# Extra context rows in rounds of three depths, and the turn of the second cross attention ahead of its scores

## The chip, the cores and the metric

The kernel runs on one core of a Trainium2 chip. TensorE does the matmuls and transposes, VectorE, ScalarE and GpSimd the work between them, and SyncE starts the DMAs. The metric is the time of one execution in microseconds (us) on the device, lower is better; of several runs the median counts.

## The reference, cut to what matters

Two decoder layers on `x` of 16 batches x 56 rows x 256 columns, each with layer norm, self attention, cross attention to a context of 16 x 1500 x 128, and a feed-forward part. The change is in the cross attention of layer 1. It attends twice with the same queries: to the first 1484 rows of the context, and to the last 16 ("extra context rows", DCA), whose keys and values have weights of their own:

```python
y_dca = y[:, -DCA:, :]                      # DCA = 16
y_main = y[:, :-DCA, :]
kv_dca = (y_dca @ Wkv_dca + bkv_dca).reshape(b, DCA, 2, H, HD)
k_dca = _ln(kv_dca[:, :, 0], kn_dca_w, kn_dca_b)
v_dca = kv_dca[:, :, 1]
q = _ln((x @ Wq + bq).reshape(b, s1, H, HD), qn_w, qn_b)
...
ctx = _attn(qT, k.transpose(0, 2, 1, 3), v.transpose(0, 2, 1, 3))
ctx_dca = _attn(qT, k_dca.transpose(0, 2, 1, 3), v_dca.transpose(0, 2, 1, 3))
ctx = ctx + DCA_WEIGHT * ctx_dca
return ctx @ Wo + bo
```

There are H = 16 heads of HD = 16 columns. Queries and keys are layer-normalised head by head.

## The kernel before

Every engine has its own instruction stream, written out by hand in the order in which it is to run; a `wait(engine, step, index)` holds the engine until the step of that name has been done for that tile, and everything behind it in the stream waits too. The kernel is a row of stages: self attention 0, cross attention 0, mixing, self attention 1, the extra context rows, cross attention 1, experts.

**Extra context rows.** The rows of `x` lie in NT = 8 tiles of R = 112 rows (two batches). A round handles a pair of them (G = 2), so there are four rounds; in round i the pair is `js` and the next pair is `after`. For each tile the work is, with the lines of the profile:

- layer norm: VectorE statistics (L1586) and aggregate (L1590), GpSimd adds epsilon and takes the power -0.5 (L2209, L2211), VectorE normalises (L1594), TensorE transposes into PSUM bank 0 (L562), ScalarE copies into `xT` (L1186)
- queries: TensorE `dca_queries` (L1032), VectorE adds the bias (L2021), ScalarE squares (L1490), VectorE sums per head (L2024), GpSimd scales and takes the power -0.5 (L2333, L2335), VectorE normalises (L2032, `dca_normal_queries`), TensorE transposes (L1040, `dca_queries_T`), ScalarE copies with weight and bias (L1497)
- masked keys: VectorE spreads the 16 keys over the heads (L2038, `dca_masked_keys`); masked queries: VectorE writes the queries for cross attention 1 into `Qall` (L2083)
- attention: scores on TensorE (L1072), largest and difference on VectorE (L1606, L1608, `less_largest`), exponential on ScalarE (L1528), transposes of the probabilities (L1082) and their copy (L1531), weighted values (L1088), reciprocal and product on VectorE (L1616, L1625, `normal_context`)
- output: `context_out` transposes (L631), ScalarE copies with the value bias (L1225, L1226), TensorE multiplies with `wo_x1`, a one-row matmul with the bias first (L570, L574, `project`), VectorE adds to `x` (L1636, `add_rows`).

In round i, `js` goes through attention and output while `after` goes through layer norm and queries. On VectorE the order is: norm of `after`, `less_largest` of `js`, bias and sums of `after`, `normal_context`, masked queries of `js`, normal queries of `after`, masked keys of `after`, `add_rows` of `js`. The first pair's norm and queries are made in the last round of self attention 1. When all rows are added, SyncE stores `x`, loads the first context parts, and cross attention 1 starts.

**Cross attention 1** (`cross_attention(1)`) goes over 16 batches x 12 context tiles in a pipeline of slots, one tile a slot: in slot u every engine works on tiles that are so many slots old. On TensorE a slot has the keys and values of a tile (L690 to L692, L743), weighted values of an old one (L777), key transposes (L752, which wait for VectorE's `normal_keys`, L1794), and scores (L761). Once a batch, in slot TURN, TensorE transposes the running maxima (`maxima_T`, seven matmuls, L811) and VectorE reduces them (`maxima`, two instructions, L1744); in the next slot TensorE spreads them to all partitions (L823), ScalarE copies them (L1348), and VectorE subtracts them from the new batch's scores (L1804). ScalarE squares the new keys (L1289) and copies the scores (L1310).

## Time and profile before

| | us |
|---|---|
| median of 3 runs | 2656.95 (2656.66 to 2662.8) |
| the profiled execution | 2656.5 |
| its span, first to last instruction | 2654.7 |
| granted TensorE clock, mean | 0.971 |
| TensorE / VectorE / GpSimd / ScalarE busy | 2444.4 / 1984.7 / 1787.5 / 1655.7 |
| extra context rows, four rounds | 1638.45 to 1713.30 |
| first keys of cross attention 1 (L690) | 1720.54 |

The busy shares tell which engine has no room left in a stage, not what a stage waits for; for that the rows of the section below are needed. Clock 1.00 is 2.4 GHz, 0.50 is 1.2 GHz.

### The profile page before, as it was taken

How to read it: one execution, taken by the hardware profiler on the slowest of the kernel's cores; microseconds unless marked ns; L12 is line 12 of the kernel's file. 1: busy time of each engine (PE TensorE's matmuls, PEld its weight loads, DVE VectorE, ACT ScalarE, POOL GpSimd, SP SyncE). 2: the span in 40 equal slices, each digit the busy share in tenths (PEclk: the TensorE clock that was granted, in tenths of full speed). 3: DMA queues.
4: the chain of work that ended last, by engine and by line, in shares of the span. 5: the costliest groups of instructions: out<-in, count | busy, mean ns of one | idle time of the engine just before them, and what ended most of it. 6: DMA issues, size and time to landing. Idle time of an engine off the chain costs nothing.

```text
span 2654.7 us, 54321 instructions
## 1 busy us (share of the span) xinstructions
PE 2444.4 (92%) x16666; PEld 1683.1 (63%) x16666; DVE 1984.7 (75%) x2994; ACT 1655.7 (62%) x4993; POOL 1787.5 (67%) x963
## 2 busy tenths in 40 slices
PE   6898999999999999999998888699999999998798
PEld 5566767777777777777775666455555555555555
DVE  4365898888888888888887466568787787877554
ACT  3334776767666676667763223279888888888411
POOL 1044798888888888888883112398888888888200
PEclk9699999999999999999999899699999999999899
DMA  4001000000000000000001200100000000000200
GB/s 146 0 32 36 13 24 18 24 22 21 23 20 23 20 24 19 25 23 20 19 10 37 74 8 1 32 21 19 19 17 19 16 19 17 19 19 2 75 4 11
DMA packets 51919, 65.82 MB, mean 25 GB/s; under 512 B 4900, under 2 KB 48360, under 8 KB 50280
## 3 DMA queue, kind: packets, MB, share of 16 engines
q1 hardware_dynamic: 51656, 62.53, 7.9%
q8 instruction: 139, 2.28, 0.4%
q14 instruction: 124, 1.02, 0.1%
HBM read 58.58 MB, written 3.93 MB: 24 GB/s over the span
## 4 chain that ended last, share of the span: by engine, by line
PE 71%; DVE 13%; issue 7%; ACT 6%; POOL 2%; DMA 1%; DVEq 1%; SPq 0%; ACTq 0%; POOLq 0%
PE PS L761 10%; PE PS L798 8%; PE PS L690 8%; PE PS L692 8%; PE PS L691 8%; PE PS L574 5%; PE PS L823 3%; PE PS L1140 3%; PE PS L777 3%; PE PS L752 2%; PE PS L903 2%; DVE big L1735 2%; DVE ssr L1695 2%; PE PS L743 2%; DVE big L1707 1%
## 5 line engine op out<-in xcount | busy, mean ns | idle before, releaser
L2245 POOL TENSOR_TENSOR rkr<-ssr,nhalf 125x16 f32<-125x16 f32 x192 | 655.3, 3428 | 100.6 <-DVE ssr L1787 100.4
L2228 POOL TENSOR_TENSOR rkr<-vek,nhalf 125x16 f32<-125x16 f32 x192 | 613.3, 3194 | 17.7 <-issue 1.8
L690 PE MATMUL PS<-w_hi,c_hi 128*125 128x512 f32 x960 | 488.9, 509 | 22.2 <-ACT mdiag L1281 7.6
L1695 DVE TENSOR_REDUCE ssr<-big 125x4 f32<-125x512 f32 x448 | 295.9, 681 | 157.2 <-ACT big L1275 154.3
L692 PE MATMUL PS<-w_hi,c_lo 128*125 128x512 f32 x960 | 380.4, 396 | 0.0
L691 PE MATMUL PS<-w_lo,c_hi 128*125 128x512 f32 x960 | 380.3, 396 | 0.0
L1275 ACT ACTIVATE big<-PS 125x512 f32<-125x512 f32 x448 | 272.8, 614 | 96.0 <-DVE ssr L1695 94.7
L761 PE MATMUL PS<-big,keyT 128*125 (+3 forms) x768 | 326.5, 548 | 0.2 <-ACT big L1310 0.2
L1281 ACT ACTIVATE xT<-PS 125x128 f32<-125x128 f32 x640 | 180.8, 282 | 232.5 <-PE PS L692 231.6
L1724 DVE TENSOR_TENSOR big<-big 125x896 f32<-125x896 f32 (+1 forms) x264 | 289.5, 1096 | 15.0 <-ACT big L1310 10.2
L1338 ACT ACTIVATE big<-big 125x896 f32<-125x896 f32 (+1 forms) x288 | 275.4, 958 | 6.2 <-DVE big L1804 5.8
L2209 POOL TENSOR_SCALAR lnve<-lnmv 112x1 f32<-112x1 f32 x42 | 9.3, 221 | 385.5 <-DVE lnmv L1590 247.8
L798 PE MATMUL PS<-big 125*128 125x448 f32 x576 | 243.7, 547 | 16.2 <-ACT big L1338 14.3
L1804 DVE TENSOR_TENSOR big<-big 125x896 f32<-125x896 f32 (+2 forms) x288 | 238.7, 832 | 24.6 <-ACT big L1348 20.0
L690 PEld LDWEIGHTS PS<-w_hi,c_hi 128*125 128x125 f32 x960 | 179.7, 187 | 112.2 <-issue 69.4
L2238 POOL TENSOR_TENSOR big<-big 125x672 f32<-125x672 f32 x132 | 227.6, 1724 | 14.5 <-ACT big L1348 14.5
L691 PEld LDWEIGHTS PS<-w_lo,c_hi 128*125 128x125 f32 x960 | 180.2, 188 | 75.0 <-issue 52.6
L692 PEld LDWEIGHTS PS<-w_hi,c_lo 128*125 128x125 f32 x960 | 178.9, 186 | 45.8
L2225 POOL TENSOR_SCALAR vek<-ssr 125x16 f32<-125x16 f32 x192 | 90.9, 473 | 136.8 <-DVE ssr L1695 135.9
L1281 ACT ACTIVATE mdiag<-PS 125x128 f32<-125x128 f32 x640 | 181.4, 283 | 0.1
L761 PEld LDWEIGHTS PS<-big,keyT 128*125 128x125 f32 (+1 forms) x768 | 129.6, 189 | 75.0 <-issue 75.0
L798 PEld LDWEIGHTS PS<-big 125*128 125x128 f32 x576 | 103.7, 189 | 99.4 <-issue 72.4
(291 smaller groups left out, 5168.1 us busy)
## 6 DMA issues: line engine op xcount, KB each, us to landing
big<-in_ctxT_dram SPq DMA_DIRECT2D x128, 187.5 KB, 2.4
big<-in_ctx_dram SPq DMA_DIRECT2D x64, 187.5 KB
big<-in_w_dram SPq DMA_DIRECT2D x1, 2560.0 KB, 9.8
big<-in_wq_x_dram SPq DMA_DIRECT2D x1, 2048.0 KB, 8.0
big<-in_wo_x_dram SPq DMA_DIRECT2D x1, 2048.0 KB, 16.9
vo_out<-vo SPq DMA_DIRECT2D x1, 2048.0 KB, 6.2
big<-in_factors_dram SPq DMA_DIRECT2D x1, 2048.0 KB, 8.8
vo<-vo_out SPq DMA_DIRECT2D x4, 448.0 KB, 3.9
```

Source lines behind the costliest of these rows:

```text
L690: pe.matmul(out, l_hi, r_hi, start=True, stop=False)
L691: pe.matmul(out, l_hi, r_lo, start=False, stop=False)
L692: return pe.matmul(out, l_lo, r_hi, start=False, stop=not more)
L761: ins = pe.matmul(PS[0:n_rows, 2 + m, 0:W], keyT[:, t % 3, m, 0:n_rows], Qall[:, b, m, :], start=True, stop=True)
L798: ins = pe.matmul(PS[:, 4 + m, 0:W], cxn[0:CR, t, :], p[0:CR, m * W:(m + 1) * W], start=(t == 0), stop=(t == CT - 1))
L1275: act.activation(sqr[0:CR, i % 2, :], PS[0:CR, key_bank(t, n), :], ACT.Square).then_inc(act_sq.sem, 1)
L1281: act.activation(scrap[h % 2][0:CR, :], PS[0:CR, key_bank(t, n), h * XD:(h + 1) * XD], ACT.Square, accum_out=ssr[0:CR, t % 2, 4 * n + h:4 ...
L1338: act.activation(p, p, ACT.Exp, scale=(XD, HD)[X] ** -0.5).then_inc(act_p.sem, 1)
L1695: dve.tensor_reduce(ssr[0:CR, t % 2, 4 * n:4 * n + 4], sqr[0:CR, (sum(SUMS[:t]) + i) % 2, :].rearrange("p (h d) -> p h d", h=4), AX.X, ALU ...
L1724: dve.tensor_tensor(Mx[0:n_rows, :], Mx[0:n_rows, :], s, ALU.max).then_inc(dve_mxr.sem, 1)
L2228: pool.tensor_tensor(rkr[0:CR, t % 6, :], vek[0:CR, t % 2, :], nhalf[0:CR, 0:H], ALU.pow)\
L2245: pool.tensor_tensor(rkr[0:n_rows, t % 6, :], ssr[0:n_rows, t % 2, :], nhalf[0:n_rows, 0:H], ALU.pow)\
```

## The change

Extra context rows. The layer norm of a pair is made two rounds ahead (statistics, rows, transposes and copies of pair i + 2 in round i; that of pair 1 in the last round of self attention). The output rows of pair i - 1 (L570, L574) are computed in round i, after the scores of pair i, and added there; they get places of their own in PSUM (`DCA_ROWS`: bank 2, and the second half of bank 0), and for that TensorE waits for the add before its layer norm transposes. VectorE's stream is put in another order, tile by tile: the masked queries, the adds and the masked keys come before `normal_context`. The rounds are written out in place of loops on VectorE, ScalarE and GpSimd. Cross attention 1: in slot TURN, `maxima_T` comes ahead of the scores on TensorE, and `maxima` ahead of the context split and the subtraction on VectorE; cross attention 0 keeps its order.

```diff
+DCA_ROWS = ((2, 0), (0, D))
@@ TensorE, cross_attention, slot
+                    if X == 1 and turn is not None:
+                        maxima_T(1, turn)
                     if spread is not None:
                         to_all_partitions(mcol, (pe_mb, X * B + spread))
...
-                    if turn is not None:
-                        maxima_T(X, turn)
+                    if X == 0 and turn is not None:
+                        maxima_T(0, turn)
@@ TensorE, last round of self attention 1
                 else:
+                    norm_T(range(G), 4 * NT)
                     dca_queries(range(G))
                 self_probabilities_T(js, NT, lambda j: (act_e, NT + j))
                 self_weighted(js, NT)
+                if not more:
+                    norm_T(range(G, 2 * G), 4 * NT)
                 context_out(js, NT, SA, wo1, None)
@@ TensorE, the four rounds
+            for i in range(NT // G):
+                js, after = pair(i), pair(i + 1)
+                if after:
+                    dca_queries(after)
+                dca_scores(js)
+                if i > 0:
+                    dca_rows(pair(i - 1))
+                dca_probabilities_T(js)
+                if pair(i + 2):
+                    if i > 0:
+                        wait(pe, dve_x, 4 * NT + js[0] - 1)
+                    norm_T(pair(i + 2), 4 * NT)
+                dca_weighted(js)
+                dca_context_T(js)
+                if after:
+                    dca_queries_T(after)
+            dca_rows(js)
@@ ScalarE, the four rounds
+            for i in range(NT // G):
+                js, after = pair(i), pair(i + 1)
+                if after:
+                    dca_query_squares(after)
                 for g, j in enumerate(js):
                     wait(act, dve_z, 2 * NT + j)
                     act.activation(DCA.Z[:, g, :], DCA.Z[:, g, :], ACT.Exp, scale=HD ** -0.5).then_inc(act_e.sem, 1)
...
+                if pair(i + 2):
+                    norm_T(pair(i + 2), 4 * NT)
                 context_out(js, 2 * NT, DCA, bvcol)
-                if more:
+                if after:
                     dca_queries_T(after)
@@ VectorE, cross_attention, slot
+                    if X == 1 and turn is not None:
+                        maxima(B + turn)
...
-                    if turn is not None:
-                        maxima(X * B + turn)
+                    if X == 0 and turn is not None:
+                        maxima(turn)
@@ VectorE, last round of self attention 1
-                    dca_query_sums(range(G))
+                    norm_stats(range(G, 2 * G), 4 * NT, 4 * NT)
+                    dca_query_bias(range(G))
+                    for j in range(G):
+                        dca_query_sum(j, j)
+                    norm_rows(range(G, 2 * G), 4 * NT)
                 normal_context(js, NT, SA)
                 if not more:
-                    dca_normal_queries(range(G))
                     dve.wait_ge(act_kd, 4)
                     dca_masked_keys(range(G))
+                    for j in range(G):
+                        dca_normal_query(j, j)
                 add_rows(js, 3 * NT, banks=(3, 6))
@@ VectorE, the four rounds
+            for i in range(NT // G):
+                js, after, next_but_one = pair(i), pair(i + 1), pair(i + 2)
+                if next_but_one:
+                    norm_stats(next_but_one, 4 * NT, 4 * NT)
+                if after:
+                    dca_query_bias(after)
+                if next_but_one:
+                    norm_rows(next_but_one, 4 * NT)
+                for g, j in enumerate(js):
+                    if after:
+                        dca_query_sum(g, after[g])
+                    dca_less_largest(g, j)
+                dca_masked_queries(0, js[0])
+                if i > 0:
+                    dca_add_rows(pair(i - 1))
+                dca_masked_queries(1, js[1])
+                if after:
+                    dca_masked_keys(after)
+                    dca_normal_query(0, after[0])
                 normal_context(js, 2 * NT, DCA)
+                if after:
+                    dca_normal_query(1, after[1])
+            dca_add_rows(js)
@@ GpSimd
-            with loop(pool, 0, NT // G) as i:
-                js = [i * G + g for g in range(G)]
-                norm(js, 4 * NT, 1e-5)
-                for g, j in enumerate(js):
+            norm(pair(0), 4 * NT, 1e-5)
+            for i in range(NT // G):
+                if pair(i + 1):
+                    norm(pair(i + 1), 4 * NT, 1e-5)
+                for g, j in enumerate(pair(i)):
                     wait(pool, dve_q1ss, j)
```

## Rows read from the trace of the kernel before

**Rows 1.** Busy time by stage, the four rounds: stretch, length, busy of each engine, clock.

```profile
1638.45:1658.00 19.55, 12.08 (x68) 7.79 (x68) 12.84 (x32) 4.90 (x15) 9.58 (x8) 0.86 0.00 0
1658.00:1678.07 20.07, 13.54 (x68) 8.78 (x68) 12.82 (x31) 4.95 (x15) 9.58 (x8) 0.76 0.00 1
1678.07:1698.35 20.28, 13.73 (x68) 8.98 (x68) 12.83 (x31) 4.95 (x15) 9.58 (x8) 0.75 0.00 0
1698.35:1713.30 14.95, 12.95 (x52) 7.51 (x52) 8.57 (x17) 2.77 (x9) 0.00 (x0) 0.50 0.01 1
```

**Rows 2.** Chain of waits, second round: start, length, what.

```profile
1671.49 1.17 POOL big L2333
1672.74 3.63 POOL big L2335
```

**Rows 3.** Timeline of VectorE, second round: start, length, instruction, idle before.

```profile
1658.65 0.74 DVE L1586 BATCH_NORM_STATS2 lnst<-x 112x6 f32 x2
1659.31 0.41 DVE L1590 BATCH_NORM_AGGREGATE lnmv<-lnst 112x2 f32<-112x6 f32 x2
...
1669.51 4.09 DVE L2083 TENSOR_TENSOR big<-big,hmask 128x896 f32 x4
...
1676.39 0.43 DVE L2032 TENSOR_TENSOR big<-big 112x256 f32<-112x256 f32 x1 [2.44 <-POOL big L2335]
1676.73 1.43 DVE L2038 TENSOR_TENSOR big<-big,hmask 128x256 f32<-128x256 f32 x4
1678.07 0.75 DVE L1636 TENSOR_TENSOR x<-x,PS 112x256 f32 x2
```

**Rows 4.** Timeline of GpSimd, second round.

```profile
1668.50 2.91 POOL L2335 TENSOR_TENSOR big<-big,nhalf 112x16 f32<-112x16 f32 x1
```

**Rows 5.** Busy time in stretches of 2 us, columns as in rows 1.

```profile
1656.00:1658.00 2.00, 0.64 (x2) 0.29 (x2) 1.69 (x6) 0.46 (x1) 0.27 (x1) 0.50 0.00 0
...
1666.00:1668.00 2.00, 1.76 (x21) 1.36 (x19) 0.83 (x3) 1.27 (x4) 0.00 (x0) 0.94 0.00 0
```

**Rows 6.** Timeline of TensorE and ScalarE, first and second round.

```profile
1649.56 0.44 PE L631 MATMUL PS<-ident,big 128*128 128x128 f32 x2 [0.19 <-DVE big L1625]
1650.54 1.12 PE L574 MATMUL PS<-big 128*112 128x256 f32 x4
1651.59 0.68 PE L570 MATMUL PS<-rows,ones 1*112 1x256 f32 x2
...
1662.71 3.62 PE L1032 MATMUL PS<-big,xT 128*112 128x256 f32 x8
...
1674.54 0.54 ACT L1497 ACTIVATE big<-PS,lncol 128x224 f32<-128x224 f32 x1 [3.82 <-PE PS L1040]
```

**Rows 7.** Timeline of TensorE and VectorE, last round.

```profile
1698.92 2.00 PE L1072 MATMUL PS<-big 128*64 128x128 f32 x16 [1.13 <-DVE x L1636]
...
1702.96 2.14 PE L1088 MATMUL PS<-big 128*64 128x136 f32 x16
...
1704.20 0.26 DVE L1616 RECIPROCAL big<-PS 128x16 f32<-128x16 f32 x1 [2.36 <-PE PS L1088]
...
1707.65 2.05 PE L574 MATMUL PS<-big 128*112 128x256 f32 x4
...
1710.75 2.05 PE L574 MATMUL PS<-big 128*112 128x256 f32 x4
```

**Rows 8.** Busy time, most of cross attention 1, columns as in rows 1.

```profile
1800.00:2450.00 650.00, 604.62 (x7255) 367.70 (x7255) 519.16 (x769) 557.84 (x1087) 568.90 (x166) 1.00 0.06 17
```

**Rows 9.** Timeline of all engines, one turn of cross attention 1.

```profile
1860.06 0.91 PE L811 MATMUL PS<-ident,big 125*128 125x125 f32 x7
...
1861.01 1.13 DVE L1744 TENSOR_REDUCE mcol<-PS 128x4 f32<-128x500 f32 x2 [1.44 <-PE PS L811]
...
1862.02 0.38 ACT L1289 ACTIVATE squared<-PS 125x256 f32<-125x256 f32 x1 [0.86 <-PE PS L743]
...
1862.65 0.43 PE L752 MATMUL PS<-ident,big 125*128 125x125 f32 x2 [0.15 <-DVE big L1794]
```

121 lines of the change are left out of this document (58 added, 63 removed).

## The prediction, made before the result was known

> **What bounds the kernel now.** I read three views, always of the two stages that the diff touches. First the busy time by stage: the extra context rows take four rounds of two tiles, 19.6, 20.1, 20.3 and 14.95 us [rows 1]. No engine fills a middle round: VectorE works 12.8 of 20.1 us, TensorE 13.5 (partly at half clock), GpSimd 9.6, ScalarE 5.0. So a round is bounded by a chain, not by an engine. Second, the chain of waits of one round [rows 2]: the query sums of the next pair go to GpSimd, and VectorE sits idle 2.44 us until the second power is done [rows 3, 4]; only then come the second query normalisation (L2032), the masked keys (L2038), the two residual adds (L1636), and behind those, in VectorE's queue, the layer norm of the pair after (L1586), whose result has to pass GpSimd, VectorE, TensorE and ScalarE before TensorE can start its queries. Everything is in series because one round looks only one round ahead. Third, the second cross attention, around one "turn" (the place where the running maxima of a batch are transposed and reduced) [rows 8, 9]. There TensorE is the bound: it is busy 604.6 of 650 us, 93% at 2.4 GHz, with ScalarE and GpSimd at 86 and 88%, and in a turn it idles 0.15 us before the key transposes (L752).
>
> The clock belongs to the bound. Granted TensorE clock is 1.00 at the start, 0.76 and 0.75 in the middle rounds, and 0.50 (1.2 GHz) in the whole last round [rows 1]. It is down in the 2 us from 1656, where TensorE has 0.64 us of work because it waits, as VectorE does, for GpSimd; it is back at 2.4 GHz from 1666 on, after the run of queries [rows 5].
>
> **The extra context rows, step by step.** The diff pulls three things apart: layer norm two rounds ahead, the output rows (L570, L574) and their adds one round later, and on VectorE the masked queries (L2083) and masked keys moved into the time in which GpSimd computes powers. No arithmetic is added or dropped: the instructions of a round stay, their order changes. I count a round from the first query matmul.
>
> Middle round (the one that has all parts). (a) TensorE's queries for both tiles: 3.6 us at 1.2 GHz [rows 6], and VectorE's second bias add begins 0.1 later: 3.8. I take 1.2 GHz, because TensorE now idles some 2 to 4 us before the last transposes of a round, as it does before the fall at 1656. (b) VectorE then runs without a wait as far as I can see: its 12.8 us [rows 1] less the statistics and aggregates (0.74 + 0.41, which now run while TensorE turns round), less the first bias add (0.42) and the second query normalisation (0.43) [rows 3] is 10.8; four steps that need the result of the one before add some 0.3: 11.1. What could make it wait: GpSimd gets its first sum at 5.3 us (bias adds 0.4, layer norm rows 0.7 and the sum 0.4 after 3.8), needs 2.9 and a short step ahead of it, then 1.2 + 3.6 us [rows 2, 4], so it is done at 13.2, and the second normalisation is due at 14.9: covered by 1.7 us, of which 0.7 goes if the first power is slower too. TensorE: scores 2.0 [rows 7], output rows of the pair before at 2.4 GHz 1.66 per tile (0.68 + 1.12, overlapping) [rows 6], transposes, then its new wait for the residual add, behind which the layer norm transposes and the weighted values are queued; the add is done at about 10.0 (less_largest and sums till 7.25, one masked query 2.05, adds 0.7), the values at 12.0, and VectorE wants them at 13.7: covered too. (c) The turnaround: a context transpose and a query transpose (0.44 each for a pair of matmuls), ScalarE's copy 0.54 [rows 6], hand-overs 0.3: 1.7. Sum 3.8 + 11.1 + 1.7 = 16.6 us against 20.1.
>
> First round: no output rows of a pair before (0.75 of adds less), and the queries still run at 2.4 GHz as the stage's start does (1.7 less), transposes at its end at 1.2 GHz (0.4 more): 14.6. Third: no layer norm left (0.75 less): 15.9. The stage starts about 0.75 us after the 1638.45 of rows 1, because in the last self attention round GpSimd gets two more layer norms (it moves 0.4 us) and TensorE 0.8 us of transposes ahead of the output rows.
>
> Last round: this one gets longer. In TensorE's queue stand now scores 2.0, then the output rows of the pair before, 3.1 us a tile at 1.2 GHz (1707.65 to 1710.75) [rows 7], then half of the probabilities' transposes 0.7, a copy 0.4 and the first tile's values 1.1 (half of 2.14) [rows 7]: VectorE's first reciprocal, 5.3 us into this round before, starts at 10.6 (2.0 + 6.2 + 2.2 and hand-overs). The masked queries that used to come behind it are now hidden in front of it. From that reciprocal to the end is 9.1 us as before (1704.20 to 1713.30) [rows 1, 7]: 19.7 us against 14.95.
>
> Sum of the stage: 0.75 + 14.6 + 16.6 + 15.9 + 19.7 = 67.5 against 74.85 (1638.45 to 1713.30): **-7.3 us**. Bounds: with 2.4 GHz throughout, rounds of 14.2, 14.9, 14.1 and 12.7 (7.2 of VectorE's work to its first reciprocal, 5.5 from there with output rows of 1.66 a tile) make 56.7: -18.1. With 1.2 GHz from the end of the first round on, TensorE itself is the chain: queries 3.8, scores 2.0, rows 6.2, transposes 1.4 and 1.3, values 2.1, turnaround 2.6: 19.4 for a middle round. So 19.4 and 18.7 stand in place of 16.6 and 15.9, and with the last round unchanged the stage is at -1.7.
>
> On that clock: in the last round before, TensorE is busy 12.95 of 14.95 us and stays at 0.50 to the end [rows 1]; so I leave the new last round at 1.2 GHz too. The Trainium skill says otherwise (TensorE: Matmul & The Clock Gate, What's actually happening): the slow state is the default, and how busy the engine has been of late lifts it. By that page the new last round, busy from its start, would come to the 12.7 us of the bound at 2.4 GHz instead of 19.7; the row does not agree with it.
>
> The loops of VectorE, ScalarE and GpSimd over the rounds become straight code. The rounds before follow one another without a gap on VectorE (1678.07 + 0.75, then L1586 at 1678.73), so a loop's end costs nothing and neither does its absence.
>
> **The early turn.** In 16 turns the seven transposes (L811, 0.91 us) go ahead of the scores, and VectorE's two reductions (L1744, 1.13) ahead of the context split and the subtraction. TensorE has the same work in another order. Before, VectorE waited 1.44 us for the transposes, and its next key normalisation, which comes behind, kept TensorE waiting 0.15 [rows 9]. Now the transposes are done at about 1859.5, the reductions at 1860.65, the subtraction at 1861.7, the key normalisation at 1862.1 in place of 1862.6, and TensorE, free at 1862.43, starts L752 0.22 us earlier. ScalarE gets the scores 0.8 us later and ends its copy at 1862.0, just when its next squares begin; it idled 0.86 us there [rows 9]: covered. Gain 0.22 x 16 = 3.5 at most, since a later wait may eat some of it, and nothing at least; I take **-3**.
>
> **Forecast.** 2656.95 - 7.3 - 3 = 2646.7. The profiled execution took 2656.5 us with a span of 2654.7, so rows and median stand 0.5 us apart. What tells from no change is 0.3%, 8 us: under 2649 is faster.
>
> **Rivals.** (1) The clock doesn't come back after the queries, as in the last round before; it decides once the output rows take 3.1 us a tile in the middle rounds. -1.7 - 3: 2652. For it: scores and 1-row matmuls left it low there; against: the queries raised it in all three rounds. Chance 0.15. (2) It comes back in the last round too, or never falls: -14 to -18, minus 3: 2636 to 2640. For it: the queries did raise it in the middle rounds [rows 5]; against it the 0.50 of a whole busy round [rows 1]. The Trainium skill's rule above is on its side. Chance 0.12. (3) GpSimd becomes the bound: its powers now lie under 6.2 us of VectorE instructions with two SBUF inputs (4.09 + 1.43 + 0.7). If it had to stand still for those, it would end at 5.3 + 6.2 + 6.2 = 17.7, 2.8 after the normalisation is due; three rounds, +8: 2655. Against it: the power at 1668.50 took 2.91 us under L2083, as short as any, and L2083 took 1.02 a piece, though the next took 3.6 [rows 3, 4]. The Trainium skill (SBUF — State Buffer, SBUF: two separate sides) states that VectorE instructions with two SBUF inputs and GpSimd exclude each other for a whole instruction; by it the time would be this rival's 2655, and the 2.91 does not agree. Chance 0.12. (4) The other side, slower: the early turn costs. If what is put off (scores by 0.91, subtraction by 1.13) lay on the chain in each of 16 turns, 2649.7 + 16 x 2.04 = 2682. It decides once ScalarE's copy ends later than the next keys, 0.1 us away in my sum. Against it the idle 0.86 of ScalarE, which is about what its scores are late, and the 1.44 of VectorE, more than its subtraction is [rows 9]. Chance 0.06. The forecast itself: 0.55, own range 2642 to 2651 (turn 0 to -5; phase of the clock at the start of the next stage +-3).
>
> **Numbers.** Faster: three quarters of the forecast's 0.55, rival 2, and a little of rival 1: 0.56. Slower: rival 4 nearly whole: 0.05. Same: the rest, 0.39. The range 2640 to 2655 leaves out rival 4, part of rival 2 and the edge of rival 3: under 2 in 10.
>
> **What would show it.** Right: middle rounds of 16 to 17 us, VectorE's idle before L2032 gone, L574 at 1.12 us in the middle and 2.05 in the last round, which is near 20 us; first L690 of the next stage about 7 us earlier; the wait before L752 in a turn gone, batches 0.2 us shorter. Wrong if L2032 still waits for GpSimd (3), if L574 shows 2.05 in the middle (1) or 1.12 at the end (2), or if ScalarE's copy of scores (L1310) in a turn holds up the squares (4).

## The result

| | before | after |
|---|---|---|
| median of the runs beside each other (8 and 8) | 2658.61 us | 2642.34 us |
| ratio | | 0.9946, 95% interval 0.9932 to 0.996 |
| profiled execution, its span | 2656.5, 2654.7 | 2641.56, 2639.7 |
| granted TensorE clock, mean | 0.971 | 0.973 |
| first keys of cross attention 1 | 1720.54 | 1708.11 |

The change makes the kernel 14.3 us faster (0.54% of 2656.95, interval 10.6 to 18.1); 10.3 were forecast. Single runs of one kernel scatter by 11 us here and by up to 22 us further down, so the ratio is the number to trust.

The four rounds of the profile after, busy time by stage, counted from the first query matmul (the last one from its scores), and below them a stretch of cross attention 1 as in [rows 8]. Columns as in [rows 1]: length, busy of PE, PEld, DVE, ACT, POOL, clock, DMA share, GB/s.

```profile
1640.90:1655.06 14.16, 8.50 (x57) 6.05 (x57) 12.32 (x31) 4.96 (x15) 9.36 (x10) 0.76 0.00 0
1655.06:1671.62 16.56, 12.52 (x68) 8.21 (x69) 11.52 (x26) 5.06 (x15) 7.54 (x7) 0.81 0.01 1
1671.62:1687.60 15.98, 11.77 (x64) 7.84 (x64) 10.97 (x24) 4.32 (x13) 6.65 (x4) 0.82 0.00 1
1687.60:1700.85 13.25, 11.10 (x64) 7.03 (x64) 8.40 (x16) 3.06 (x9) 0.00 (x0) 0.93 0.01 2
1789.00:2439.00 650.00, 607.37 (x7250) 369.48 (x7248) 520.70 (x768) 558.30 (x1086) 560.41 (x166) 0.99 0.06 17
```

Three rounds are within 0.5 us of the 14.6, 16.6 and 15.9 of the forecast. The last one is not 19.7 but 13.25, at a clock of 0.93.

VectorE in the second round after (L2067 bias add, L2135 masked queries, L1679 adds, L2085 masked keys, L2079 query normalisation), then the two powers of GpSimd, whose length is the second number.

```profile
1657.11 0.42 DVE L2067 TENSOR_TENSOR big<-PS,big 112x256 f32<-112x256 f32 x1 [2.64 <-PE PS L1040]
...
1664.03 0.75 DVE L1679 TENSOR_TENSOR x<-x,PS 112x256 f32<-112x256 f32 x2
1664.69 2.09 DVE L2135 TENSOR_TENSOR big<-big,hmask 128x896 f32<-128x896 f32 x2
1666.70 1.43 DVE L2085 TENSOR_TENSOR big<-big,hmask 128x256 f32<-128x256 f32 x4
...
1669.63 0.41 DVE L2079 TENSOR_TENSOR big<-big 112x256 f32<-112x256 f32 x1
```

```profile
1660.69 2.91 POOL L2406 TENSOR_TENSOR big<-big,nhalf 112x16 f32<-112x16 f32 x1
...
1664.26 2.90 POOL L2406 TENSOR_TENSOR big<-big,nhalf 112x16 f32<-112x16 f32 x1
```

The idle 2.44 us ahead of the second query normalisation [rows 3] is gone: the second power ends at 1667.16 and is wanted at 1669.63. Both powers run their shortest length of before [rows 4] although L2135, two SBUF inputs, lies over the second one. What matters is how a GpSimd instruction begins. In the first round of the same trace the second power begins 0.86 us before the end of an L2135:

```profile
1644.78 2.91 POOL L2406 TENSOR_TENSOR big<-big,nhalf 112x16 f32<-112x16 f32 x1
1647.77 0.49 POOL L2404 TENSOR_SCALAR big<-big 112x16 f32<-112x16 f32 x1
1648.34 3.62 POOL L2406 TENSOR_TENSOR big<-big,nhalf 112x16 f32<-112x16 f32 x1
```

I compared all 224 of these short steps and powers in the fourteen traces. The 166 that don't begin under a VectorE instruction with two SBUF inputs take 0.20 or 2.90 to 2.92 us; the 58 that do take 0.49 to 1.16 (the short step ends 0.06 behind VectorE's instruction) or 3.61 to 3.62. VectorE's masked queries are not longer for it: 1.08 to 1.11 us a piece under a running power, 1.08 to 1.09 elsewhere. In the second round the residual adds, one of whose inputs is in PSUM, stand where the second power begins, so it starts at once.

TensorE in the same round and in the last one (L1040 queries, L1082 scores, L581 output rows, L697 keys of the next stage).

```profile
1655.06 3.71 PE L1040 MATMUL PS<-big,xT 128*112 128x256 f32 x8 [0.42 <-issue]
...
1687.60 1.95 PE L1082 MATMUL PS<-big 128*64 128x128 f32 x16 [0.37 <-ACT big L1536]
...
1690.10 1.12 PE L581 MATMUL PS<-big 128*112 128x256 f32 x4
...
1708.11 0.76 PE L697 MATMUL PS<-w_hi,c_hi 128*125 128x512 f32 x1 [5.38 <-ACT c_hi L1362]
```

Queries at 1.2 GHz (3.71 us for eight) as assumed, output rows of the last round at 2.4 GHz (1.12, where 2.05 was assumed from [rows 7]).

One turn of cross attention 1 after, all engines; it answers to [rows 9].

```profile
1845.47 0.43 PE L759 MATMUL PS<-ident,big 125*128 125x125 f32 x2 [0.94 <-DVE big L1838]
1845.74 0.91 PE L818 MATMUL PS<-ident,big 125*128 125x125 f32 x7
...
1846.69 1.14 DVE L1788 TENSOR_REDUCE mcol<-PS 128x4 f32<-128x500 f32 x2 [0.93 <-PE PS L818]
...
1848.20 0.91 ACT L1349 COPY big<-PS 125x896 f32<-125x896 f32 x1 [0.85 <-PE PS L768]
...
1849.62 0.43 PE L759 MATMUL PS<-ident,big 125*128 125x125 f32 x2
```

VectorE now waits 0.93 us for the transposes instead of 1.44, ScalarE waits 0.85 for its scores, and the next key transposes follow without the 0.15 of before: from one key transpose to the next this takes 4.15 us (1845.47 to 1849.62).

### The profile page after: what moved, and what is told of

Its sections match the earlier page's. It is cut to its first block, busy times and chain, and to the rows that moved or that the text cites. A ratio compares the mean times of both kernels' runs of the same rounds, so it can differ in the third digit from the quotient of the medians.

```text
span 2639.7 us, 54179 instructions
## 1 busy us (share of the span) xinstructions
PE 2441.0 (92%) x16666; PEld 1682.5 (64%) x16666; DVE 1985.7 (75%) x2994; ACT 1657.9 (63%) x4993; POOL 1776.4 (67%) x963
## 3 DMA queue, kind: packets, MB, share of 16 engines
q14 instruction: 135, 1.11, 0.1%
## 4 chain that ended last, share of the span: by engine, by line
PE 73%; DVE 13%; ACT 6%; issue 6%; DMA 1%; POOL 1%; DVEq 1%; SPq 0%; ACTq 0%; POOLq 0%
PE PS L768 10%; PE PS L697 8%; PE PS L805 8%; PE PS L699 8%; PE PS L698 8%; PE PS L581 5%; PE PS L784 3%; PE PS L830 3%; PE PS L1179 3%; PE PS L759 3%; PE PS L912 2%; DVE big L1779 2%; PE PS L750 2%; DVE ssr L1739 2%; DVE big L1751 1%
## 5 line engine op out<-in xcount | busy, mean ns | idle before, releaser
L2316 POOL TENSOR_TENSOR rkr<-ssr,nhalf 125x16 f32<-125x16 f32 x192 | 647.5, 3386 | 104.6 <-DVE ssr L1831 104.0
L697 PE MATMUL PS<-w_hi,c_hi 128*125 128x512 f32 x960 | 493.3, 514 | 22.1 <-ACT mdiag L1320 8.1
L1314 ACT ACTIVATE big<-PS 125x512 f32<-125x512 f32 x448 | 273.1, 615 | 96.1 <-DVE ssr L1739 95.0
L768 PE MATMUL PS<-big,keyT 128*125 (+3 forms) x768 | 329.3, 552 | 0.2 <-ACT big L1349 0.2
L1768 DVE TENSOR_TENSOR big<-big 125x896 f32<-125x896 f32 (+1 forms) x264 | 289.5, 1096 | 16.3 <-ACT big L1349 11.5
L805 PE MATMUL PS<-big 125*128 125x448 f32 x576 | 243.0, 545 | 16.5 <-ACT big L1377 14.5
L697 PEld LDWEIGHTS PS<-w_hi,c_hi 128*125 128x125 f32 x960 | 180.0, 188 | 115.0 <-issue 70.5
L2309 POOL TENSOR_TENSOR big<-big 125x672 f32<-125x672 f32 x132 | 227.5, 1723 | 14.4 <-ACT big L1387 14.4
L768 PEld LDWEIGHTS PS<-big,keyT 128*125 128x125 f32 (+1 forms) x768 | 131.1, 191 | 76.4 <-issue 76.4
## 6 DMA issues: line engine op xcount, KB each, us to landing
big<-in_wo_x_dram SPq DMA_DIRECT2D x1, 2048.0 KB, 17.1
```

The source lines that it names most:

```text
L697: pe.matmul(out, l_hi, r_hi, start=True, stop=False)
L768: ins = pe.matmul(PS[0:n_rows, 2 + m, 0:W], keyT[:, t % 3, m, 0:n_rows], Qall[:, b, m, :], start=True, stop=True)
L805: ins = pe.matmul(PS[:, 4 + m, 0:W], cxn[0:CR, t, :], p[0:CR, m * W:(m + 1) * W], start=(t == 0), stop=(t == CT - 1))
L1314: act.activation(sqr[0:CR, i % 2, :], PS[0:CR, key_bank(t, n), :], ACT.Square).then_inc(act_sq.sem, 1)
L1768: dve.tensor_tensor(Mx[0:n_rows, :], Mx[0:n_rows, :], s, ALU.max).then_inc(dve_mxr.sem, 1)
L2316: pool.tensor_tensor(rkr[0:n_rows, t % 6, :], ssr[0:n_rows, t % 2, :], nhalf[0:n_rows, 0:H], ALU.pow)\
```

## The experiments

All ratios are to the kernel before, run beside each kernel. To set the traces against each other I read the same marks in each, in us: the opening (first queries, of pair 0, to those of pair 1), three rounds from queries to queries and to the last scores, the last round from its scores to the matmul of the mask `un` (which stands some 1.3 us behind the end of the round), the sum of these, and the length of cross attention 1 from its first to its last turn.

| kernel | opening | rounds | last, to un | sum | cross attention 1 | ratio |
|---|---|---|---|---|---|---|
| before | 17.1 | 19.7, 20.1, 16.1 | 15.6 | 88.6 | 708.7 | 1 |
| after | 13.7 | 14.2, 16.6, 16.0 | 14.5 | 74.9 | 707.3 | 0.9946 |
| early turn alone | 17.0 | 20.0, 20.2, 16.1 | 15.6 | 88.9 | 701.8 | 0.9974 |
| rows alone | 17.8 | 14.2, 16.3, 16.3 | 19.6 | 84.1 | 706.4 | 0.9974 |
| norm one ahead | 15.4 | 17.2, 18.3, 15.4 | 17.5 | 83.9 | 705.9 | 0.9977 |
| rows in their own round | 17.8 | 20.2, 21.3, 20.2 | 16.6 | 96.1 | 706.1 | 1.0008 |
| VectorE's order | 17.8 | 16.5, 16.9, 16.1 | 17.6 | 84.9 | 701.4 | 0.995 |
| clock kept | 17.8 | 14.4, 14.5, 15.7 | 17.5 | 79.9 | 697.9 | 0.9904 |
| turn in both | 17.8 | 14.1, 16.5, 15.0 | 17.5 | 80.8 | 705.7 | 0.9989 |
| last round's order | 17.8 | 14.2, 16.4, 15.0 | 21.2 | 84.6 | 701.4 | 0.9954 |
| code moved | 17.8 | 14.2, 16.3, 15.2 | 17.5 | 80.9 | 705.5 | 0.9951 |
| clock kept, more | 17.8 | 15.1, 14.5, 13.9 | 13.8 | 75.1 | 699.5 | 0.9877 |
| clock kept, end alone | 17.8 | 14.2, 16.5, 15.0 | 17.5 | 80.8 | 709.2 | 0.9938 |
| clock kept, rounds alone | 13.7 | 13.9, 15.2, 13.9 | 13.8 | 70.5 | 698.8 | 0.9887 |

(Each line is one profiled execution; the ratios are over all runs.)

Two columns hold more than the edits. The opening of the changed kernel is the same code in eleven of these kernels, and it takes 13.7 in two of the traces and 17.8 in nine, where the clock is low for some 10 us of it. And cross attention 1 is crossed by stretches at 1.2 GHz, none to five of them up to its 15th turn, which make a batch of 46.5 us 1.7 to 1.9 longer each. The time from the first to the 15th turn, less half of the time at 1.2 GHz in it, is 657.0 before and 655.2 with the rows alone (old turn), 651.3 to 652.8 in the nine kernels with the early turn and no transposes in the rounds, and 648.5 to 648.7 in the three with them. The last batch, 46.1 to 50.8 us, follows none of the edits.

### The two parts, each alone

The kernel before with the early turn only:

```diff
+                    if X == 1 and turn is not None:
+                        maxima_T(1, turn)
                     if spread is not None:
                         to_all_partitions(mcol, (pe_mb, X * B + spread))
...
+                    if X == 1 and turn is not None:
+                        maxima(B + turn)
```

> The kernel before with the early turn alone. Theory: the two parts add up; the trace after shows the stretch from the first keys of cross attention 1 to its last turn 2.4 us shorter, so -2.4 us, 0.1%, below what the times can tell, but the trace must show the 0.15 us before the key transposes (L752 of before) gone and turns 0.3 us nearer together. Rival: the stretch is shorter only by the phase of the clock; then the turns stay 46.9 us apart as before.

The changed kernel with the old turn, so the rows only:

```diff
-                    if X == 1 and turn is not None:
-                        maxima_T(1, turn)
...
-                    if X == 0 and turn is not None:
-                        maxima_T(0, turn)
+                    if turn is not None:
+                        maxima_T(X, turn)
```

> The changed kernel with the turn put back to its old place. Theory: the gain is nearly all in the extra context rows, 12 us (0.9955 of before). Rival: the clock's return in the last round was luck of that one execution; then the mean of the runs is nearer the forecast's -7 (0.997) and this trace may show the last round near 20 us.

Measured: 0.9974 (0.996 to 0.9988) and 0.9974 (0.9962 to 0.9986), 6.9 us each. Together they make 13.8, the whole is 14.3: the parts add up, within intervals of some 3.5 to both sides each. By the run the turn is worth 3.2 to 10.6 us. In the traces a usual batch goes from 46.84 to 46.57 us with the turn alone and to 46.52 in the changed kernel: the turn's slot from 4.41 to 4.15, and in the changed kernel another slot of every second batch from 3.48 to 3.39. That is 4.0 to 4.8 over 15 batches. The stretch from the first keys to the first turn, 48.0 instead of 49.4, is no gain: the mark itself has moved in its slot, from 1.77 to 0.27 behind the key transposes, and to those it is 47.6 before and 47.7 with the turn alone. The trace of the rows alone has an unlucky last round (19.6 to `un`, where four others with these rounds have 14.5 to 17.5), at the lower clock.

### The depth of the rounds

Layer norm one round ahead, as before, with all else changed (TensorE's part; the other streams likewise):

```diff
                 if after:
+                    norm_T(after, 4 * NT)
                     dca_queries(after)
...
-                if pair(i + 2):
-                    if i > 0:
-                        wait(pe, dve_x, 4 * NT + js[0] - 1)
-                    norm_T(pair(i + 2), 4 * NT)
```

> The changed kernel with the layer norm one round ahead again, the rest as changed. Theory: from the end of VectorE's second query normalisation to the first query matmul it was 4.1 us before (1658.6 to 1662.7) and is 1.6 to 2.0 now, and norm rows (0.7) leave the middle of the round, so middle rounds grow by 1.7 to 18.3, in all +4 us against the changed kernel. Rival: the layer norm was hidden anyway and the order of VectorE's stream did it all: +0.

Measured 0.9977 (0.9963 to 0.9991), 8 us over the changed kernel by the two ratios, with some 5 to both sides. The first two rounds are 17.2 and 18.3; the stage's sum is 83.9, 3 over the 80.9 of the kernel with the moved code, which has the changed kernel's rounds. VectorE at a round's end:

```profile
1670.56 0.75 DVE L1613 BATCH_NORM_STATS2 lnst<-x 112x6 f32<-112x256 f32 x2
1671.22 0.41 DVE L1617 BATCH_NORM_AGGREGATE lnmv<-lnst 112x2 f32<-112x6 f32 x2
1672.50 0.41 DVE L1624 TENSOR_SCALAR xn<-x,lnmv,lnrs 112x256 f32<-112x256 f32 x1 [0.86 <-POOL lnrs L2270]
1673.38 0.41 DVE L1624 TENSOR_SCALAR xn<-x,lnmv,lnrs 112x256 f32<-112x256 f32 x1 [0.47 <-POOL lnrs L2270]
```

This is the turnaround of before: statistics, a wait of 0.86 and one of 0.47 for GpSimd, and only after that the transposes and the queries.

Output rows in their own round (VectorE's adds move with them):

```diff
-                if i > 0:
-                    dca_rows(pair(i - 1))
...
-            dca_rows(js)
+                dca_rows(js)
```

> The changed kernel with output rows and adds back in their own round, ahead of the next query transposes on TensorE. Theory: the output rows (3.3 us at 2.4 GHz, 6.2 at 1.2) now stand between VectorE's last step and the next queries: rounds 0 to 2 grow by 2.6 to 5.5 us each, the last is shorter by 1 to 3: +6 to +13 us against the changed kernel, most of the gain gone. Rival: TensorE has time for them while GpSimd works, as in the kernel before: within 2 us.

Measured 1.0008 (0.9995 to 1.0021): 16 us over the changed kernel, more than the 6 to 13 expected, and nothing is left of the whole edit's gain. The stage's sum agrees, 96.1 against 80.9. TensorE and VectorE at the end of its second round:

```profile
1673.50 2.05 PE L581 MATMUL PS<-big 128*112 128x256 f32 x4
1675.48 1.19 PE L577 MATMUL PS<-rows,ones 1*112 1x256 f32 x2
1676.60 2.05 PE L581 MATMUL PS<-big 128*112 128x256 f32 x4
```

```profile
1675.58 0.42 DVE L1677 TENSOR_TENSOR x<-x,PS 112x256 f32<-112x256 f32 x1 [3.55 <-PE PS L581]
1678.68 0.42 DVE L1677 TENSOR_TENSOR x<-x,PS 112x256 f32<-112x256 f32 x1 [2.68 <-PE PS L581]
```

The rows stand at the end of the chain and run at 1.2 GHz there (the granted clock is 0.50 from 1667.4 to 1681, so it had fallen before TensorE's wait of 2.64 us at 1671.14): VectorE waits 3.55 and 2.68 for them. In the changed kernel they run one round later, right behind queries and scores, and take 1.12. So the delay takes them off the end of the chain and, in the middle rounds, puts them where the clock is high; the two were not tried apart.

### VectorE's order

`normal_context` back ahead of the masked queries and keys:

```diff
+                normal_context(js, 2 * NT, DCA)
                 dca_masked_queries(0, js[0])
...
                     dca_masked_keys(after)
-                normal_context(js, 2 * NT, DCA)
```

> The changed kernel with VectorE's old order inside a round (context, masked queries, query normalisations, masked keys), layer norm and output rows as changed. Theory: the masked work no longer lies under GpSimd's powers and under TensorE's values: VectorE waits for the values (ready about 12 us into a middle round, because they stand behind the add), then has 1.3 + 4.1 + 0.8 + 1.4 us in front of the next scores; but queries can start after the normalisations, so middle rounds of 18 to 19 us, +2 us each, and a last round 4 us longer or the same: +4 to +9 us against the changed kernel. Rival: the order of VectorE is worth nothing once norm and rows are moved: +0 to +1.

Measured 0.995 (0.9931 to 0.997): the same as the changed kernel within the intervals. The wait is there, but most of it is won back behind it. VectorE, first reciprocal of the first round:

```profile
1656.05 0.26 DVE L1659 RECIPROCAL big<-PS 128x16 f32<-128x16 f32 x1 [3.87 <-PE PS L1108]
```

It stands 3.87 us for the weighted values. The rounds are 16.5, 16.9, 16.1 against the 14.2, 16.3, 15.2 of the kernel with the moved code, whose rounds are the changed kernel's with the same opening; the sum is 84.9 against 80.9. So the stage shows 4.0 us, the low end of my theory of 4 to 9, and the run shows about 1, with an interval of some 6 to both sides. The size is not settled between these. Of the three things that the diff pulls apart the output rows are worth most; whether the layer norm (3 by the stage, 8 by the ratio) or this order (4 and 1) is worth least is not told.

### The turn in both cross attentions

```diff
-                    if X == 1 and turn is not None:
-                        maxima_T(1, turn)
+                    if turn is not None:
+                        maxima_T(X, turn)
```

> The changed kernel with the early turn in cross attention 0 too. Theory (the turn pays only where the key transposes wait for VectorE's next normalisation): cross attention 0 has no key transposes, its scores wait for nothing of the turn, so nothing is gained, and the scores of VectorE (L1735 of before) start 0.9 to 2 us later in 16 turns: 0 to +10 us. Rival: an early turn is good in itself: -5 us as in cross attention 1.

Measured 0.9989 (0.9974 to 1.0004), 11 us over the changed kernel; the profiled cross attention 0, from its first to its last turn, grows from 1107.8 to 1124.7 us. TensorE at such a turn:

```profile
1291.11 0.97 PE L818 MATMUL PS<-ident,big 125*128 125x125 f32 x7 [1.65 <-DVE big L1766]
```

There the running maxima are not ready when TensorE comes to them: it stands 1.65 us, with the scores behind it. So the same move is a gain of 0.3 us a turn in one stage and a loss of 0.7 (by the ratios) to 1 us (by the trace) in the other. This is what the prediction's rival 4 described, in the stage that it was not about.

### The last round in another order

In the last round alone the output rows of the pair before come behind the weighted values, and VectorE's masked queries and adds behind `normal_context`. TensorE also waits for those adds before the last output rows.

```diff
-                if i > 0:
+                if 0 < i < NT // G - 1:
                     dca_rows(pair(i - 1))
...
+                if not after:
+                    dca_rows(pair(i - 1))
```

> The changed kernel with the last round in another order: TensorE does the output rows of the pair before after the weighted values, VectorE the masked queries after the context product. Theory: in the last round there is no GpSimd power to hide, so the masked queries (4.1 us) in front of the context product are on the path, and so are the output rows in front of the probabilities; with both behind, the last round takes 11 us at 2.4 GHz or 17 to 18 at 1.2 GHz in place of 13.25 or 19: -2 us. Rival: TensorE is the bound of the last round in any order, as it has the same work: within 0.5 us in the trace at the same clock.

Measured 0.9954 (0.9936 to 0.9971): no gain. TensorE in its last round:

```profile
1688.06 2.03 PE L1082 MATMUL PS<-big 128*64 128x128 f32 x16 [0.37 <-ACT big L1539]
...
1692.13 2.14 PE L1108 MATMUL PS<-big 128*64 128x136 f32 x16
1694.20 1.19 PE L577 MATMUL PS<-rows,ones 1*112 1x256 f32 x2
1695.32 2.05 PE L581 MATMUL PS<-big 128*112 128x256 f32 x4
...
1705.47 2.05 PE L581 MATMUL PS<-big 128*112 128x256 f32 x4
```

From 1688.06 to the last row's end, 1707.5, it is 19.5 us with TensorE busy 18.7 of them and at 1.2 GHz throughout, where my theory had 17 to 18: in this order TensorE is the bound of the round once the clock is down. No trace has the changed kernel's own order at 1.2 GHz to the end, so that it would cost the 19.7 of the forecast is likely but not shown.

### Keeping the clock

Short transposes of the identity matrix into an unused part of a PSUM bank, whose result nobody reads, where TensorE otherwise waits. They are no part of the reference's work and change none of it.

```diff
+            def keep_busy(n):
+
+                for _ in range(n):
+                    pe.transpose(PS[:, 5, 384:512], ident[:, :], ident[:, :])
...
                 dca_weighted(js)
+                keep_busy((12, 6, 12, 0)[i])
                 dca_context_T(js)
...
             dca_rows(js)
+            keep_busy(6)
...
             pe.matmul(PS[:, 4, 0:QW], ident[:, :], un, start=True, stop=True)
+            keep_busy(20)
```

> The changed kernel with 12, 6 and 12 transposes of the identity that nobody reads in TensorE's pauses before the context transposes of rounds 0 to 2, 6 after the last output rows and 20 before cross attention 1. They add 2.6, 1.3, 2.6 us at 2.4 GHz inside pauses of 2.3 to 4 us. Theory (the clock is a term of its own, as the bounds of the prediction had it): granted clock 1.00 through the stage, queries of both tiles 2.0 instead of 3.7 us, middle rounds 15 us, last round 13, first keys of cross attention 1 at 2.4 GHz: -5 us against the trace after (-11 us against the trace of e2_rows_only, where the last round ran at 1.2 GHz). Rival: identity transposes don't hold the clock; then they run at 1.2 GHz, take 5 us instead of 2.6 and make the rounds longer: +3 us or more.

Measured 0.9904 (0.9883 to 0.9925), 11 us under the changed kernel. TensorE, queries of the second round and output rows of the last:

```profile
1656.75 1.95 PE L1040 MATMUL PS<-big,xT 128*112 128x256 f32 x8 [1.05 <-issue]
...
1690.08 2.05 PE L581 MATMUL PS<-big 128*112 128x256 f32 x4
```

The queries take 1.95 instead of 3.71 and that round 14.5 instead of 16.6; the last round is still partly at 1.2 GHz. But the sum of the rounds, 79.9, is only 1 us below the 80.8 of the kernels with the rounds of the changed one (code moved, turn in both), and most of the rest of the 11 us lies in cross attention 1, which has no such transposes: 697.9 us, where the kernels with the early turn and no transposes in the rounds have 701.4 to 709.2. Some of that is stretches of low clock; without them a difference of 3 to 4 us stays (648.6 against 651.3 to 652.8, above). That much is a stall of TensorE, gone at the two places where its loop over the groups of four batches jumps back. In the changed kernel it looks like this:

```profile
2043.14 1.67 PE L768 MATMUL PS<-big,keyT 128*125 x4
2046.78 0.50 PE L697 MATMUL PS<-w_hi,c_hi 128*125 128x512 f32 x1 [1.98 <-issue]
```

TensorE waits 1.98 us for no other engine. The kernel before has the same (2.07 us at 2059.22). The two places cost 4.3 us over the usual slots in the kernel before, 4.9 in the changed one (1.1 of it in a slot at low clock), and 0.1 to 0.2 each with the transposes. The wait is the loop's jump itself, TensorE's `COMPARE_BRANCH`, in ns (least, median, most; the least is the loop's last pass, which doesn't jump): the kernel before, the changed one, and the one with most transposes.

```profile
L885 PEldq COMPARE_BRANCH  x3: 87/3483/3992, 2055.2 to 2436.1; - x3
L894 PEldq COMPARE_BRANCH  x3: 88/3020/3299, 2043.0 to 2424.0; - x3
L894 PEldq COMPARE_BRANCH  x3: 88/357/361, 2035.4 to 2408.4; - x3
```

The transposes had also moved the code of that loop, so two more theories were to be told apart.

Waits without the transposes, meant as the same number of instructions:

```diff
             pe.matmul(PS[:, 4, 0:QW], ident[:, :], un, start=True, stop=True)
+            for _ in range(112):
+                pe.wait_ge(pool_init, 19)
```

> The changed kernel with 112 waits on a semaphore that is long complete added to TensorE's program, right behind the one matmul of the mask (un) ahead of the second cross attention, where TensorE stands idle for 5.38 us anyway. The kernel with the short transposes added as many instructions to TensorE's program (56 transposes of a weight load and a matmul each) ahead of the second cross attention's loop, and two or three stalls of TensorE at that loop's back edge, 1.98 us of them behind L768 at 2046.78 in the changed kernel, were gone from it. Theory A (the stall is in fetching TensorE's program, and where the program lies decides it): the stalls at the back edge are gone here as well, and the kernel takes 3 to 6 us less than the changed kernel, 0.992 to 0.9935 of the kernel before. Theory B (the state of the clock at the stage's start, or the order of the work, decides it): the stalls stay, and the time is that of the changed kernel, 0.994 to 0.996; up to 3 us more if the 112 waits take longer than the idle time.

More transposes in the rounds:

```diff
-                keep_busy((12, 6, 12, 0)[i])
+                keep_busy((18, 10, 26, 8)[i])
```

> The kernel with the short transposes, with more of them in the rounds: 18, 10, 26 and 8 behind the weighted values of the four rounds in place of 12, 6, 12 and 0. There the clock fell for 3.4 us at 1671.5 and for 13.7 us at 1685.2, and the last round ran partly at 1.2 GHz (L581 2.05 us at 1690.08). If activity between the dependent steps is what keeps the clock, the last round now runs at 2.4 GHz and the stage is 3 to 4 us shorter; the extra transposes cost up to 1 us where nothing hides them. With theory A on the back edge the 64 further instructions move the loop's code once more, and the stalls of 2 to 6 us may come back; with theory B they stay away, and the kernel is at 0.988 to 0.990 of the kernel before.

Measured: 0.9951 (0.9933 to 0.9969) for the moved code, which is the changed kernel's time, and the stalls are there:

```profile
2051.87 0.50 PE L697 MATMUL PS<-w_hi,c_hi 128*125 128x512 f32 x1 [0.98 <-issue]
...
2054.50 0.38 PE L784 MATMUL PS<-big,vo 125*17 125x56 f32 x12 [0.96 <-issue]
```

But this run moved the code only half as far as meant. The 112 waits became 56 instructions with two waits each, of which the profile has 54:

```profile
L1145 PEldq EVENT_SEMAPHORE  x54: 51/51/51, 1708.6 to 1714.3; - x54
L894 PEldq COMPARE_BRANCH  x3: 88/2443/2687, 2048.9 to 2430.9; - x3
```

So it doesn't refute theory A. With more transposes (176 instructions ahead of the loop in place of 112) the stall stays away from both jumps, and the time is 0.9877 (0.9853 to 0.9901), or 2628.76 us; one wait of 1.94 us that names no engine stands at 2414.14, 5.7 us behind the loop's end, where no other kernel has one.

Then the two places of the transposes apart, each with the counts of the last kernel: around `un` alone, and in the rounds alone.

```diff
-                keep_busy((18, 10, 26, 8)[i])
```

> The changed kernel with short transposes at its stage's end alone: 6 ahead of the matmul of the mask (un) and 20 behind it, none in the rounds. The rounds should be those of the changed kernel (14.2, 16.6, 16.0 and 13.3 us, and the last one up to 19.7 where the clock is low), and the first keys of the second cross attention start 0 to 1.5 us sooner than the changed kernel's 6.0 us behind un. Theory B1 (the stalls at the loop's back edge, at the 87th and 135th key transposes, come with the clock's state at the start of the second cross attention): they are gone here, and the kernel takes 4 to 6 us less than the changed kernel. Theory B2 (they come with something in the rounds): they stay, and the kernel is within 2 us of the changed kernel.

```diff
-            keep_busy(6)
...
-            keep_busy(20)
```

> The kernel with the most short transposes less those at the stage's end: 18, 10, 26 and 8 in the four rounds, none around un. The rounds should be those of that kernel (18, 15.1, 14.6 and 27.7 us from one group of queries to the next and to un, all but the first at 2.4 GHz), so that the stage keeps its 5 us of gain over the changed kernel. Under theory B1 the stalls at the back edge are back and it takes 4 to 6 us more than that kernel; under theory B2 they stay away, and it takes 0 to 2 us more.

Measured: 0.9938 (0.9918 to 0.9959) for the end alone, within the interval of the changed kernel and with the stalls in its trace; 0.9887 (0.9861 to 0.9912) for the rounds alone, the same as with both, and no stall. Theory B1 gets no support: so many transposes at the stage's end, and their clock, don't remove the stall. B2, that something in the rounds removes it, fits, and theory A fits just as well, because the two kernels also differ in how far the loop's code has moved. Counted in instructions put in ahead of the loop (a transpose is a weight load and a matmul), with the two long jumps:

| kernels | instructions more | the jumps |
|---|---|---|
| changed kernel, end alone, code moved | 0, 52, 56 | 3.3 and 3.0; 2.9 and 2.9; 2.4 and 2.7 us |
| clock kept; rounds alone; more | 112, 124, 176 | 0.36 us each |

The packets of the queue that the profile calls instruction (q8, 16 KB each, mostly one every 8 to 14 us) go with the same division: around each long jump two of them start 3.1 to 3.6 us apart, in all eleven kernels with the stall, and never less than 5 apart there in the three without. That makes the loading of TensorE's own program, and so the place of the loop in it, the more likely cause; a run that moves the code by 112 without touching the rounds would decide, and was not made. The rounds of this kernel, columns as above, and its passage at the first back edge:

```profile
1644.55:1658.50 13.95, 10.17 (x75) 7.89 (x75) 12.33 (x31) 4.85 (x15) 9.14 (x10) 0.88 0.00 0
1658.50:1673.70 15.20, 12.39 (x79) 9.24 (x79) 11.52 (x26) 4.97 (x15) 7.74 (x7) 0.89 0.00 1
1673.70:1687.50 13.80, 12.21 (x90) 9.05 (x90) 10.88 (x24) 4.26 (x13) 6.51 (x4) 1.00 0.01 2
1687.50:1701.40 13.90, 11.34 (x73) 7.22 (x73) 8.29 (x16) 3.10 (x9) 1.04 (x6) 1.00 0.05 15
```

```profile
2039.08 1.67 PE L768 MATMUL PS<-big,keyT 128*125 x4
2040.23 0.75 PE L697 MATMUL PS<-w_hi,c_hi 128*125 128x512 f32 x1
```

L697 follows L768 at once. With the clock up through the last two rounds they take 13.8 and 13.9 us. Where the clock is low anyway they cost: the first round of the kernel with most of them takes 15.1 us instead of 14.2. Both kernels with these counts in the rounds beat the kernel before by 1.1 to 1.2% and the changed one by some 0.6%; between the two the intervals do not decide. Of those 16 us the stage has some 6 (75.1 against 80.9, same opening), the missing stall some 3; the rest was not pinned down.

## Why the prediction was right, and where it was not

The forecast (2646.7, range 2640 to 2655) held: 2656.95 x 0.9946 is 2642.6. Its steps:

- **Middle round, 16.6 forecast.** 16.6 in the profile after, and 16.3 to 16.5 in the five other traces whose rounds have this code and no transposes. Its three terms hold too: 3.75 us to the second bias add (3.8 forecast), 11.2 of VectorE without a wait for GpSimd (11.1), 1.6 of turnaround (1.7). GpSimd was done 1.1 earlier than forecast, since its second step and power took 0.49 and 2.90 where the sum had 1.2 and 3.6. The experiments show which edit it comes from: with the norm one round ahead it is 18.3, with the output rows in their own round 21.3, with VectorE's old order 16.9, which is little.
- **First and third round, 14.6 and 15.9.** 14.2 and 16.0 in the profile after; 14.1 or 14.2 and 15.0 to 16.3 in those five.
- **Start of the stage, 0.75 late.** This step failed. I put the first queries of the rounds 0.75 behind VectorE's start of before (1638.45), which is 13.3 us behind the queries of pair 0. The profile after has 13.7, but nine of the ten kernels of the experiments with the same opening have 17.8: there the clock falls in the last round of self attention 1 already, for instance for 10.2 us from 1633.7 in the kernel with the moved code. The code up to there is the changed kernel's, so this differs from execution to execution. I had taken the 2.4 GHz of the kernel before for granted there. In its usual form this term is 4.5 us short.
- **Last round, 19.7.** This step failed the other way, by the size of the clock's part. In the profile after the clock comes back at about 1689 and the round takes 13.25; where it comes back some 10 us into the round it takes 16.2 (17.5 less the 1.3 to `un`) in three traces and 18.3 in the rows alone; the full 19.5 was seen only with the clock down all the way, in the kernel with the other order. Forecasting 1.2 GHz to the end because the row of before stood at 0.50 [rows 1] was wrong in all five traces of this round. Why the clock comes back in this round, and so early in one of them, is open: the work is the same in all five. The Trainium skill (TensorE: Matmul & The Clock Gate, What's actually happening), by whose rule recent activity lifts the clock, would have given the 12.7 of the bound, and the 13.25 of the profile after is close to it; the 19.5 us at 1.2 GHz with TensorE busy 18.7 of them, as the 12.95 of 14.95 in [rows 1], do not agree with it.
- **The stage, -7.3.** From the queries of pair 0 to the end of the rounds the forecast means 80.1 us; the profile after has 73.6, and of the four other kernels with the same rounds three (turn in both, code moved, end alone) have 79.5 to 79.6 and the rows alone 82.8. Before it is 87.4. So the usual gain is 7.8 and agrees with the -7.3, but by luck: two errors of 4.5 and of about 5 (of that 3.5 in the last round) cancel in it. The 13.8 of the profile after and the 4.6 of the rows alone are the two ends of a clock that falls here or there. The run of the rows alone gives 6.9.
- **The turn, -3.** The direction and the mechanism held: VectorE's wait and the wait before the key transposes go, ScalarE's later copy is covered. The size is somewhat low: 0.27 to 0.32 us a batch in the traces, where 0.22 was forecast, so 4.0 to 4.8; the run gives 6.9, with an interval of 3.2 to 10.6.
- **Rival 1** (the clock stays down in the middle rounds, 2652): not seen; L581 takes 1.12 there. **Rival 2** (the clock comes back in the last round, 2636 to 2640): its mechanism is what the profile after shows, and in part the four other traces of this round. That the median lies between it and the forecast fits, but the size of the clock's part in it was not measured. **Rival 3** (GpSimd stands still under VectorE's instructions with two SBUF inputs): its price is refuted, its mechanism in part real. A power that runs already is not held (2.90 us under L2135), one that begins under L2135 is, by 0.7 us (3.62 in the first round); the second power is still done 1.1 to 2.5 us before it is wanted. The Trainium skill's statement (SBUF — State Buffer, SBUF: two separate sides) that the two exclude each other for a whole instruction, whichever starts first, agrees with the 58 GpSimd instructions that were held and does not agree with VectorE's, which take 1.08 to 1.11 us under a power that began before them. The forecast's argument from the 2.91 at 1668.50 saw only this second side. **Rival 4** (the early turn costs): not in cross attention 1; shown in cross attention 0, at 1 us a turn.
- **The loop's end on VectorE, ScalarE and GpSimd, at nothing**: nothing contradicts it, it was not tried by itself. TensorE's loop in cross attention 1 does cost something at its back edge, before and after alike, and so is no part of the difference.

What stays open: what decides where the clock falls and comes back from one execution to the next, and whether it is the place of the loop's code alone that makes TensorE's jump take 2.4 to 4.0 us or 0.36. All fourteen traces agree with the place; none of them excludes that the changed rounds, 340 us earlier, have a part in it.

## What to carry to other kernels

In a chain that crosses four engines, look first for what can be done a round later, off the end of the chain: the output rows were worth 15 to 16 us here, more than the whole edit nets. Norm one round earlier (3 by the stage, 8 by the ratio) and the reordering of VectorE's stream (4 and 1) are smaller and not told apart. A stage's price at half clock and at full clock differs by several us, so a sum over a stage in which TensorE waits needs the clock of every piece, that of the piece ahead of it included; and where TensorE has idle gaps anyway, short matmuls in them can pay (some 6 us of the stage here). Beware of what else such an addition moves: another 3 us came with a loop whose code lay elsewhere. And count instructions in the trace, not in the source, when the place of the code is what you vary. A move that fills a wait in one loop must be costed anew in its twin: the same early turn gave 0.3 us a turn in one cross attention and cost 1 in the other.

## What the runs showed of the hardware

- TensorE nearly always busy for 19.5 us at 1.2 GHz without the clock coming back (last round's order), and the same engine back at 2.4 GHz some 2 us into the last round of the changed kernel. The order of the work doesn't explain it: in four more traces with the changed kernel's last round, output rows right behind the scores, TensorE is busy 12.6 to 12.8 of 13.5 us at 0.50 (11.9 in the rows alone), and the clock is back only 9.9 to 10.9 us into the round. It had fallen 1.7 us ahead of the round in the changed kernel, 2.8 to 3.8 in the others.
- 62 short transposes in four rounds keep the clock at 1.00 in the last two of them (0.82 and 0.93 in the changed kernel).
- A GpSimd instruction that reads SBUF and begins under a running VectorE instruction with two SBUF inputs is held for it (0.20 becomes 0.49 to 1.16, 2.90 becomes 3.62); one that runs already is not, and doesn't lengthen VectorE's.
- At the back edge of a long loop body TensorE's jump takes 2.4 to 4.0 us and TensorE stands 1 to 2.6 us at a time, sometimes twice, in eleven of the fourteen kernels. In the three whose loop lies 112 to 176 instructions further on the jump takes 0.36 us.
- Two waits for semaphores that follow each other in the source can be one instruction: 112 of them were 56.
